# Cross-attention and feed-forward kernel: another order of work in the opening before the first batch loop

### What is the reference?

```python
def _layernorm(x, axis=-1, eps=1e-05):
    m = jnp.mean(x, axis=axis, keepdims=True)
    v = jnp.var(x, axis=axis, keepdims=True)
    return (x - m) / jnp.sqrt(v + eps)

# x, ctx: (8, 512, 512) float32; Wq, Wk, Wv, Wo: (512, 512); 16 heads of 32; w1: (2048, 512), w2: (512, 2048)
def proj(x, W, b):
    return (x @ W.T + b).reshape(B, S, H, dk).transpose(0, 2, 1, 3)
Q, K, V = proj(query, Wq, bq), proj(key, Wk, bk), proj(value, Wv, bv)
scores = jnp.einsum('bhqd,bhkd->bhqk', Q, K) * SCALE
scores = jnp.where(band[None, None, :, :], scores, NEG)      # -64 <= key - query < 64
attn = jax.nn.softmax(scores, axis=-1)
out = jnp.einsum('bhqk,bhkd->bhqd', attn, V).transpose(0, 2, 1, 3).reshape(B, S, D)
return out @ Wo.T + bo
...
x = x + attention(_layernorm(x), ctx)
x = x + ffn(_layernorm(x))     # int8 weights, uint8 activations, each scale a global maximum
```

### What does the change do?

The order of the list changes behind V's weights, x's statistics move on VectorE from ahead of the context's low parts to behind them, the normalisation of x moves from two GpSimd operations a tile to one VectorE operation a tile, the scaled bias moves from ahead of Wq's low parts to ahead of the last of them, and the loads of the two bias rows get semaphores of their own and places behind Wv and Wo in the queue. The waits that named four small loads now name the two or the one that the work needs.

```diff
--- before.py
+++ after.py
@@ -84,8 +84,8 @@
 
     before_loop = ([("Wk", k) for k in range(KT)] + [("C", t) for t in range(TT)] + [("K", 0)]
                    + [("Wq", k) for k in range(KT)] + [("X", t) for t in range(TT)] + [("Q", 0)]
-                   + [("Wv", k) for k in range(KT)] + [("V", 0), ("K", 1), ("V", 1), ("Q", 1)]
-                   + [("Wo", k) for k in range(KT)])
+                   + [("Wv", k) for k in range(KT)] + [("K", 1), ("V", 0), ("V", 1)]
+                   + [("Wo", k) for k in range(KT)] + [("Q", 1)])
 
     fill = {0: [("K", 2)], 4: [("K", 3)], 5: [("Q", 2)], 6: [("Q", 3)], UN - 1: [("O", 0)]}
     fill_back = {1: [("O", 1)], 2: [("O", 2)], 3: [("O", 3)]}
@@ -315,6 +315,7 @@
 
         w_in = {n: sem(f"w_in_{n}") for n in "qkvo"}
         small_in = sem("small_in")
+        bv_in, bo_in = sem("bv_in"), sem("bo_in")
         x_in = sem("x_in")
         c_in = sem("c_in")
         res_in = [sem(f"res_in{t}") for t in range(TT)]
@@ -323,6 +324,7 @@
         ident_ready = sem("ident_ready")
         masks_ready = sem("masks_ready")
         x_vars = sem("x_vars")
+        roots_ready = sem("roots_ready")
         x_normed = sem("x_normed")
         work_ready = sem("work_ready")
         work_hi = sem("work_hi")
@@ -423,10 +425,10 @@
             with nc.allow_non_contiguous_dma(reason="512 biases, once"):
                 for col, vec in ((bq_c, bq), (bk_c, bk)):
                     sp.dma_start(col[:, :], vec.rearrange("(c p) -> p c", p=P)).then_inc(small_in, 16)
-            sp.dma_start(bv_row[:, :], bv.partition_broadcast(P)).then_inc(small_in, 16)
-            sp.dma_start(bo_row[:, :], bo.partition_broadcast(P)).then_inc(small_in, 16)
             sp.dma_start(w_nat["v"][:, :, :], wv.rearrange("(m p) d -> p m d", p=P)).then_inc(w_in["v"], 16)
+            sp.dma_start(bv_row[:, :], bv.partition_broadcast(P)).then_inc(bv_in, 16)
             sp.dma_start(w_nat["o"][:, :, :], wo.rearrange("(m p) d -> p m d", p=P)).then_inc(w_in["o"], 16)
+            sp.dma_start(bo_row[:, :], bo.partition_broadcast(P)).then_inc(bo_in, 16)
             for t in range(TT):
                 load_res(0, t)
 
@@ -565,16 +567,20 @@
                 pool.wait_ge(res_in[t], b * 32 + 32 if t == 0 else b * 16 + 16)
                 pool.tensor_tensor(res[:, t, :], res[:, t, :], bo_row[:, :], ALU.add).then_inc(res_biased, 1)
 
-            def newton(b, part):
+            def newton(b, part, ready=None):
 
                 y, t = rs_y[:, :].bitcast(F32), rs_t[:, :]
                 if part == 0:
                     pool.wait_ge(x_vars, b + 1)
-                for _ in range(2):
+                for n in range(2):
                     own.link(pool, pool.tensor_tensor(t, y, y, ALU.mult))
                     own.link(pool, pool.tensor_tensor(t, t, rs_mh[:, :], ALU.mult))
                     own.link(pool, pool.tensor_tensor(t, t, three_halves[:, :], ALU.add))
-                    own.link(pool, pool.tensor_tensor(y, y, t, ALU.mult))
+                    last = pool.tensor_tensor(y, y, t, ALU.mult)
+                    if ready is None or n == 0:
+                        own.link(pool, last)
+                    else:
+                        last.then_inc(ready, 1)
 
             def x_norm(t):
 
@@ -619,11 +625,9 @@
                         add_bias(b, u - (UN - TT))
 
             newton(0, 0)
-            newton(0, 1)
-            for t in range(TT):
-                x_norm(t)
-            pool.wait_ge(small_in, 64)
+            newton(0, 1, roots_ready)
             normalise(0, 0)
+            pool.wait_ge(bo_in, 16)
             batch(0, True, False)
             for b in range(1, B - 1):
                 batch(b, False, False)
@@ -974,14 +978,14 @@
 
             for n, use in enumerate(before_loop):
                 if use == ("K", 0):
-                    act.wait_ge(small_in, 64)
+                    act.wait_ge(small_in, 32)
                 if use == ("Q", 0):
                     act.wait_ge(bq_scaled, 1)
                 if use[0][0] in SPLIT:
                     take_hi(use, n, early_bank[n % 4])
                 elif use[0] in "KQ":
                     take_group(use, n, early_bank[n % 4])
-                if use == ("V", 0):
+                if use == ("K", 1):
                     exps(0, 0, range(HG))
 
             def batch(b, first, last):
@@ -1236,18 +1240,25 @@
                 dve.reciprocal(inv_w2[:, col], s_w2[:, col]).then_inc(w2_steps, 1)
 
             for n, use in enumerate(before_loop):
-                if use == ("C", 0):
+                if use == ("K", 0):
                     for t in range(TT):
                         x_stats(0, t)
-                if use == ("K", 0):
-                    dve.wait_ge(small_in, 64)
+                if use == ("X", 0):
+
+                    dve.wait_ge(roots_ready, 1)
+                    for t in range(TT):
+                        dve.tensor_scalar(x_nat[:, t, :], x_nat[:, t, :], mean_var[:, t, 0:1],
+                                          rs_y[:, t:t + 1].bitcast(F32), ALU.subtract, ALU.mult).then_inc(x_normed, 1)
+                if use == ("Wq", KT - 1):
+                    dve.wait_ge(small_in, 32)
                     dve.tensor_scalar(bq_s[:, :], bq_c[:, :], -SCALE, None, ALU.mult).then_inc(bq_scaled, 1)
                 if use[0] not in GROUPS:
                     take(use, count(before_loop[:n], SPLIT), n, early_bank[n % 4], 0, 0)
-                if use == ("V", 0):
+                if use == ("K", 1):
                     dve.wait_ge(masks_ready, 1)
                     band(0, 0, range(HG))
-                if use == ("V", 1):
+                    dve.wait_ge(bv_in, 16)
+                if use == ("V", 0):
                     reciprocal(0, 0)
 
             def keep_stats(b):
```

### What did one profiled run look like?

The page is one execution under the profiler, slowest core; times in us unless marked ns, Lnnn a source line. Parts: engine busy times, 40 slices in busy tenths (PEclk is TensorE's granted clock), DMA queues, the critical chain, the costliest instruction groups (busy, mean ns, idle before and its releaser), DMA issues.

```text
span 994.1 us, 19368 instructions
## 1 busy us (share of the span) xinstructions
PE 886.4 (89%) x6724; PEld 587.0 (59%) x6724; DVE 753.1 (76%) x2174; ACT 556.7 (56%) x1697; POOL 519.1 (52%) x563
## 2 busy tenths in 40 slices
PE   4789999999999999999999999567589998799885
PEld 3666777777777777777777777335244443234332
DVE  3466768778778777777877876877677887999885
ACT  2355656556565565665665665553584331678662
POOL 4135865865865865865875875334000000276667
PEclk8998999999999999999999999756799999999998
DMA  9200021120120120120120120711546766558854
GB/s 309 93 1 1 15 82 44 37 93 33 44 96 23 54 96 23 54 86 33 54 86 33 58 83 27 271 44 34 157 172 220 245 233 224 178 191 265 274 202 158
DMA packets 48464, 110.05 MB, mean 111 GB/s; under 512 B 7536, under 2 KB 7536, under 8 KB 47856
## 3 DMA queue, kind: packets, MB, share of 16 engines
q1 hardware_dynamic: 48368, 108.82, 32.2%
HBM read 73.67 MB, written 35.13 MB: 109 GB/s over the span
## 4 chain that ended last, share of the span: by engine, by line
PE 54%; DVE 14%; issue 12%; ACT 8%; POOL 7%; DMA 3%; SPq 0%; POOLq 0%; ACTq 0%; DVEq 0%
PE banks L670 25%; PE banks L867 9%; PE banks L761 6%; PE banks L750 6%; PE banks L780 5%; POOL y_out L646 3%; POOL x_res L640 3%; PE banks L707 3%; DMA x_res<-x_rows 2%; ACT probs L938 2%; DVE pT L1203 2%; DVE neg_max L1194 2%; DVE banks L1181 2%; PE banks L792 1%; DVE res_stats L1168 1%
## 5 line engine op out<-in xcount | busy, mean ns | idle before, releaser
L590 POOL TENSOR_TENSOR pT<-pT,sides_T 128x512 f32<-128x512 f32 x128 | 165.6, 1294 | 157.1 <-ACT pT L948 155.5
L938 ACT ACTIVATE probs<-banks,neg_max 128x128 f32<-128x128 f32 x512 | 181.9, 372 | 33.4 <-DVE neg_max L1194 31.3
L599 POOL TENSOR_TENSOR probs<-probs,recip 128x512 f32<-128x512 f32 x128 | 133.0, 1048 | 74.8 <-DVE recip L1199 74.2
L1181 DVE COPY_PREDICATED banks<-below,banks 128x256 f32<-128x256 int32 x256 | 96.6, 424 | 81.0 <-issue 80.6
L948 ACT COPY pT<-banks 128x512 f32<-128x512 f32 x128 | 75.3, 588 | 126.7 <-PE banks L761 126.7
L895 PE MATMUL banks<-w2T,hq 128*128 128x512 bf16 x512 | 120.6, 391 | 21.4 <-DVE hq L1417 21.4
L867 PE MATMUL banks<-xqT,w1T 128*128 128x512 bf16 x512 | 120.0, 384 | 0.7 <-ACT xqT L971 0.7
L780 PE MATMUL banks<-pT,v 128*32 128x128 f32 x2048 | 87.0, 288 | 23.8 <-DVE pT L1203 23.8
L938 ACT ACTIVATION_READ_ACCUMULATOR probs<-banks,neg_max 128x1 f32 x512 | 107.5, 210 | 0.0
L895 PEld LDWEIGHTS banks<-w2T,hq 128*128 128x128 bf16 x512 | 48.3, 100 | 93.5 <-DVE hq L1417 33.2
L1417 DVE CAST hq<-h 128x512 bf16<-128x512 uint8 x128 | 96.9, 811 | 3.0 <-ACT h L1077 3.0
(11 more groups left out here) (157 smaller groups left out, 1969.2 us busy)
## 6 DMA issues: line engine op xcount, KB each, us to landing
h_groups<-ring SPq DMA_DIRECT2D x14, 768.0 KB, 3.8
c_nat<-in_ctx SPq DMA_DIRECT2D x8, 1024.0 KB, 7.4
x_rows<-res SPq DMA_DIRECT2D x32, 256.0 KB, 2.0
x_in<-x_rows SPq DMA_DIRECT2D x32, 256.0 KB, 3.5
x_res<-x_rows SPq DMA_DIRECT2D x32, 256.0 KB, 4.0
h_groups<-ring SPq DMA_DIRECT2D x14, 512.0 KB, 2.9
x_nat<-in_x SPq DMA_DIRECT2D x8, 768.0 KB, 5.0
res<-in_x SPq DMA_DIRECT2D x24, 256.0 KB, 3.2
```

What stands on the lines that cost most here:

```text
L590: pool.tensor_tensor(pT[:, 2, :].rearrange("p (h q) -> p h q", h=HG), pT[:, 0, :].rearrange("p (h q) -> p h q", h=HG), sides_T[:, 1, :].un ...
L599: pool.tensor_tensor(probs[:, r, :, :], probs[:, r, :, :], recip[:, r, :].unsqueeze(2).to_broadcast([P, HG, P]), ALU.mult).then_inc(probs_ ...
L938: last = act.activation(probs[:, r, h, :], score_bank[h][:, n * 2 * P:n * 2 * P + P], ACT.Exp, scale=-1.0, bias=neg_max[:, r, h:h + 1], ac ...
L1181: last = dve.copy_predicated(four[:, :, 0, :], below[:, :].bitcast(I32).unsqueeze(1).to_broadcast([P, 2, P]), four[:, :, 1, :])
```

### What were the times without the change?

| | before |
|---|---|
| time, median of 3 runs | 996.45 us (995.19 to 998.35) |
| profiled execution: its time | 995.8 us |
| profiled execution: span | 994.1 us |
| mean granted TensorE clock | 0.947 |
| TensorE matmul busy | 886.4 us (89%) |
| VectorE busy | 753.1 us (76%) |
| ScalarE busy | 556.7 us (56%) |
| GpSimd busy | 519.1 us (52%) |
| TensorE busy in the first 57.1 us, summed over ten stretches | 36.1 us |

### What happened to the run time?

The edit saved 1.0% of the run time.

| | before | after |
|---|---|---|
| time, median | 996.97 us (995.19 to 998.35, 4 runs) | 986.66 us (985.18 to 988.76, 4 runs) |
| ratio, 95% interval | | 0.9899 (0.9883 to 0.9914) |
| profiled execution: time, span | 995.8, 994.1 us | 986.9, 985.2 us |
| mean granted TensorE clock | 0.947 | 0.949 |
| VectorE / GpSimd busy | 753.1 / 519.1 us | 754.2 / 511.1 us |

The ratio is a gain of 10.1 us, 8.6 to 11.7 by the interval. The marks in the lower rows tell where it arises in the two profiled executions: 4.6 us lie ahead of Q's product, 6.9 us ahead of the loop, 9.0 us ahead of batch 0's first row statistics, and from there on the distance stays between 8.9 and 9.7 us.

A forecast was written before the change was run, and what follows sets the result against it. The prediction took the opening as a serial chain in which TensorE mostly waits. Savings of 3.1 (or 4.7), 1.8 and 1.1 us sum to 6.0 to 7.6; it took 6.3, giving 990.1 us, range 987.2 to 993.4.

The forecast's parts named there:

- That the opening is a serial chain in which TensorE waits: Ahead of the loop, TensorE was said to be busy 36.1 of the first 57.1 us; shortening gives 6.0 to 7.6 us.
- The first half: Up to Q's product: earlier low parts and x normalised on VectorE start it near 28.7 instead of 31.83 us, 3.1 us.
- this case: K's product at full clock, so that only the roots bind Q's product: 4.7 us instead of 3.1.
- The case that it took: Wq's low parts end near 23.9 us and Q's product starts 3.1 us earlier; 6.3 us in all.
- The second half: From Wv's turns to the loop: K1 needs one low part, 1.8 us; Wo's turns before Q1, 1.1 us net.
- That the loop is unchanged and so passes on just what the opening gives: Behind the opening: the loop's code is the same, so the 6.0 to 7.6 us should reach the end whole.
- the clock only as a loss: Q's first product may stay longer at half clock, 0.43 us a matmul, not 0.23; hence 6.3 us was taken.
- The warned-of way to a slower kernel: Moved gaps keep TensorE at half clock for 48 matmuls, losing 9.6 us, ending near 999.7 us; chance of slower 0.03.

The follow-up runs named there:

- the first half alone: The changed kernel with the old order of the list behind Wv's turns: 991.94 us, ratio 0.9945 to the kernel before.
- The change's second half alone: The kernel before with K1 moved ahead of V0 and Wo's turns ahead of Q1: 992.83 us, ratio 0.9947.

### Why was the prediction wrong?

**That the opening is a serial chain in which TensorE waits: right.** The loop's first scores moved from 57.09 to 50.22 us, 6.9 us, inside the 6.0 to 7.6 us that the prediction had added up.

**Main cause of the measured outcome.** The kernel is 10.1 us faster (8.6 to 11.7), and about 7 us of that are waits of TensorE in the opening that the new order shortens. With its clock held full in both kernels, from K's product on, by extra turns in its waits, the loop starts 7.3 us earlier with the change (48.46 instead of 55.74 us). Of this, 4.75 us lie ahead of Q's product (27.23 instead of 31.98), 1.8 us at the wait for Wv's low parts (K1 needs the first of them alone, where V0 needed all four), and 0.7 us at the loop's edge. The first 4.75 us come from two parts that work only together. With x's normalisation put back on GpSimd, Q's product started at 33.46 us: the roots come later now, and GpSimd's eight operations of 1.04 us follow them. With x's statistics put back ahead of the context's low parts, it started at 32.56 us: VectorE then normalises only after Wq's low parts, at 27.95. The kernel before had 31.83 and the changed one 27.22.

**The first half, sized at 3.1 us: too small.** The step assumed K's product at half clock, so that Wq's low parts (end near 23.9 us) would bind. In the profiled execution the product started at 14.85 us after a wait of 2.0 us, where the kernel before had waited 6.4, and ran at full clock; the low parts ended at 21.7, and the roots (22.43) bound. Q's product started 4.6 us earlier. The prediction had named this case with 4.7 us, and took 6.3 us for the whole, near the lower end. The case that it took also occurred: in the execution with the first half alone, K's product ran at half clock for its first eight matmuls, and Q's product started at 27.86 us, 4.0 us earlier than before. The normalisation itself cost 0.546 us a tile where 0.54 was assumed. The Trainium skill, "VectorE: DVE Perf Modes", section "The perf-mode tier table", has a tensor with scalars in float32 out of SBUF at twice the rate of two tensors (1227 and 2293 ns for 2048 elements); this trace agrees in direction, with 0.546 us beside 0.69 us for the 128x512 subtractions, which also read a bank.

**The second half, sized at 2.9 us (1.8 and 1.1): close.** It was 2.7 us between the two profiles: 1.9 at Wv and 0.8 at the loop's edge. The change's second half alone took the kernel to 992.83 us and the first half alone to 991.94 us, from 997.76; the two shares (0.53% and 0.55%) add up to the whole change's 1.01%.

**That the loop is unchanged and so passes on just what the opening gives: this step failed.** The time came out under the range because more arrived than the opening's chain gives: 10.1 us (8.6 to 11.7), not 7.3. The code of batch 0 is the same, but TensorE's clock in it is not. In the two profiled executions it was, behind the same waits of 2.5 and 1.6 us, at half (1.2 GHz instead of 2.4) for 9.5 us before and for 3.2 us after, and batch 0 took 85.6 and 83.5 us up to its first row statistics: 2.1 us of the 9.0 us between them there. With the waits filled and the clock full it took 82.3 and 82.2 us. The prediction had the clock only as a loss, since it took Q's product to stay longer at half clock. That loss was there (4.88 us, not 4.45), but the sum over the waits has the other sign.

**Whether it is the change that takes this half clock away: shown in part.** For batch 0 it is not shown. With x's normalisation put back on GpSimd and all else as changed, the stretch there was 9.6 us long, as before. The opening is another matter. With the old order behind Wv's turns, the 48 matmuls behind the wait for Wv's low parts took 11.19 us in one execution, and 12.76 and 12.79 us in two others, where the clock fell to half behind that wait and again at the loop's first scores. With the new order, none of five executions without turns in the opening had that: 36 matmuls took 8.45 to 8.49 us and the 12 of Q1 2.99 to 3.07. So the new order also avoids a loss of 1.6 us and more that the profiled execution of the kernel before happened not to have. With every wait of the opening and the two of batch 0 filled with idle turns, the kernel before fell from 996.70 to 991.69 us. The changed one fell by 2.9 us between its medians on two chips (986.66 to 983.75), but by the ratios the two gained 5.4 and 4.5 us, and their distance went from 10.1 to 9.2 us, less than the noise. So the times do not show how much of the surplus over 7.3 us is the clock's.

How that half clock is spread over an execution is partly chance. Q's product, 12 matmuls behind the same code and the same wait, took 4.45 us in the kernel before, 4.59 us in one that differs from it only in batch 0, and 5.47 us in one that differs only behind this product. The Trainium skill, "TensorE: Matmul & The Clock Gate", section "Part 1: The HAM clock gate (the 'warmup' mystery)", says that the lower clock is the state at rest and that activity lifts it, at a point which differs from run to run of one kernel because the monitor does not start with the kernel; these three traces agree, with the clock back at full about 3, 4 and 5 us after the product's start.

**The warned-of way to a slower kernel, half clock through K1, V0, V1 and Q1: did not come.** These products ran at full clock (36 matmuls in 8.45 us, 12 in 3.03), behind waits of 1.4 us each.

**What stays open.** The measured gain (10.1 us) is 1.2 us above the 8.9 us of the two profiled spans, within its interval. Whether each execution saves the same amount of half clock can't be said, as there is one trace of each kernel. The new places of the two bias rows' loads and of the scaled bias were not tried apart; in the kernel before nothing waited for these rows, since the later of the two landed at 17.8 us (issued at 10.48, 7.3 us to landing), ahead of the end of the context's low parts at 18.87.

### What carries over to other kernels?

In an opening that every engine walks in one order, ask for each product which of its inputs it needs first, and put the work that nobody waits for yet behind it; then look at what became the latest input, since moving the statistics back paid only because the normalisation went to the faster engine in the same change. A wait of TensorE can cost more than its length: the products behind it may run at half clock (8 of 48 matmuls did, 1.6 us, in two of three executions here), so a shortened wait can give back more than the chain's durations say, and a forecast should carry that as a gain with a size from the trace, not as a risk alone. To separate the two, fill the waits with turns into a bank that is free, compare the marks in the traces, and mistrust differences of 2 us between single executions: that much lay here between two executions with the same code ahead of the mark.

### What did the runs show of the hardware?

A wait of TensorE of 2.0 us, that for Wv's low parts, was followed by half clock in two executions (granted clock 0.61 over the 4.3 us behind one, 0.55 over the 3.6 us behind another), while in the profiled execution of the kernel before the same wait had no such effect (1.00).

TensorE work that computes nothing made the kernel before 5.0 us faster (996.70 to 991.69 us): it stood only in waits, and with it no stretch from K's product at 19.16 us to 98 us was at half clock, where the kernel before had it from 17.7 to 24.8, from 31.5 to 34.9 and, in batch 0, for 9.5 us.

The granted clock of a profile can be wrong at the start: with all waits filled it reads 1.00 from 6 us on, where the first 16 turns of 128x128 take 3.65 us; 16 such turns take 1.91 us later, also at 1.00.
